# Selective scan: decay factors in three PSUM banks instead of eight SBUF buffers, C broadcasts in two banks, the second half's projections in one

### What is the reference?

```python
xn = x * rsqrt(mean(x * x) + EPS) * norm_scale
hidden, gate = split(xn @ in_w + in_b)
conv = silu(causal_conv4(hidden, conv_w) + conv_b)
ts, Bm, Cm = split(conv @ xproj_w, (64, 16, 16))
delta = softplus(ts @ dt_w + dt_b)
A = -exp(A_log)
def step(state, inp):
    h_t, d_t, g_t, B_t, C_t = inp
    dA = exp(A[None, :, :] * d_t[:, :, None])
    new = dA * state + d_t[:, :, None] * B_t[:, None, :] * h_t[:, :, None]
    y = einsum('bin,bn->bi', new, C_t) + D * h_t
    return new, y * silu(g_t)
out = scan(step) @ out_w + out_b
```

### What does the change do?

The decay factors go to PSUM banks 4 to 6 in a ring of three; their SBUF ring of eight is gone. The C broadcasts keep banks 2 and 3 (three banks before). The first half's projections keep banks 6 and 7; those of the second half take turns in bank 7, each waiting until the last is read out. The result of the first half is accumulated in bank 7, that of the second in bank 6. ScalarE's lead falls from three states to one, TensorE's from three to two, and the preparation of the second half is spread anew over the states. The number of instructions that do arithmetic and their shapes stay the same.

```diff
                     ("negA", [P, 2, SSM_N], FP32), ("ms", [P, SUP], FP32), ("ms2", [P, SUP], FP32))
-        ssm_buffers(REGION_C, REGION_D, ("bs", [P, 2, 2, W], FP32), ("dbu", [P, 6, W], FP32), ("da", [P, 8, W], FP32), ("yb", half, FP32))
+        ssm_buffers(REGION_C, REGION_D, ("bs", [P, 2, 2, W], FP32), ("dbu", [P, 6, W], FP32), ("yb", half, FP32))
         ssm_buffers(REGION_D, None, ("xT", [P, SSM_K - 1 + NT], FP32), ("zr", half, FP32), ("ez", half, FP32), ("lz", half, FP32))
...
-        YBANK, CBANK, TURN_BANK, PROD = banks[0:2], banks[2:5], banks[5], banks[6:8]
-        RESULT = PROD[0]
-        UNITS, ST_RING, SC_RING, DBU_RING, DA_RING, C_RING, HALVES = 2 * SSM_N, 4, 6, 6, 8, 3, NSUP
+        YBANK, CBANK, DABANK = banks[0:2], banks[2:4], banks[4:7]
+        PROD = (banks[6:8], (banks[7], banks[7]))
+        RESULT = (banks[7], banks[6])
+        UNITS, ST_RING, SC_RING, DBU_RING, DA_RING, C_RING, HALVES = 2 * SSM_N, 4, 6, 6, 3, 2, NSUP
         GROUP, GROUPS = 2, SSM_N // 2
...
-        PRODUCTS = (("c0", "c1", "g0", "g1", "ts", "bc", "dt0", "dt1"), ("c0", "c1", "ts", "bc", "dt0", "dt1", "g0", "g1"))
+        PRODUCTS = (("c0", "c1", "g0", "g1", "ts", "bc", "dt0", "dt1"), ("c0", "c1", "ts", "dt0", "dt1", "bc", "g0", "g1"))
...
         SSM_BESIDE = {
-            "tensor": ([("norm", 1, -1), ("c0a", 1, 0), ("c0b", 1, 0), ("c1a", 1, 1), ("c1b", 1, 2), ("ts", 1, 5), ("bc", 1, 6), ("dt", 1, 8)],
-                       [("g", 1, 1), ("result", 0, 4), ("open", 1, 7), ("open", 3, 9), ("open", 7, 12)]),
-            "scalar": ([("xn", 1, -3), ("norm", 1, -1), ("c0", 1, 3), ("c1", 1, 5), ("silu0", 1, 5), ("ts", 1, 7), ("bc", 1, 8), ("dt", 1, 10), ("exp", 1, 10), ("mid", 1, 11), ("ln", 1, 11)],
-                       [("g", 1, 3), ("open", 1, 8), ("open", 2, 9), ("silu1", 1, 10), ("open", 4, 11), ("open", 7, 14)]),
-            "vector": ([("rest", 1, 9), ("low", 1, 13), ("sum", 1, 13), ("du", 1, 13)],
+            "tensor": ([("norm", 1, -1), ("c0a", 1, 0), ("c0b", 1, 1), ("c1a", 1, 2), ("c1b", 1, 3), ("ts", 1, 5), ("dt0", 1, 6), ("dt1", 1, 7), ("bc", 1, 8)],
+                       [("g0", 1, 1), ("g1", 1, 2), ("result", 0, 4), ("open", 1, 7), ("open", 3, 9), ("open", 7, 12)]),
+            "scalar": ([("xn", 1, -1), ("norm", 1, -1), ("c0", 1, 2), ("c1", 1, 4), ("silu0", 1, 4), ("ts", 1, 6), ("dt0", 1, 7), ("dt1", 1, 8), ("exp", 1, 8), ("ln", 1, 9), ("bc", 1, 9), ("mid", 1, 11)],
+                       [("g0", 1, 2), ("g1", 1, 3), ("open", 1, 8), ("open", 2, 9), ("silu1", 1, 10), ("open", 4, 11), ("open", 7, 14)]),
+            "vector": ([("rest", 1, 10), ("low", 1, 12), ("sum", 1, 12), ("du", 1, 12)],
                        [("result", 0, 6), ("open", 0, 6), ("open", 4, 10), ("open", 5, 12), ("open", 6, 13)]),
...
                         e.wait_ge(s_last, SSM_N)
-                    V.tensor_tensor_scan(D["st"][:, u % ST_RING, :], D["da"][:, u % DA_RING, :], D["dbu"][:, u % DBU_RING, :],
+                    V.tensor_tensor_scan(D["st"][:, u % ST_RING, :], DABANK[u % DA_RING][:, :], D["dbu"][:, u % DBU_RING, :],
                                          D["last"][:, 2 * n + blk:2 * n + blk + 1] if c % 2 else 0.0,
...
                     ready(product(c, what))
-                    S.activation(D["ts"][:, :], PROD[0][0:SSM_R, :], ACT.Copy).then_inc(s_evac, 1)
+                    S.activation(D["ts"][:, :], PROD[c][0][0:SSM_R, :], ACT.Copy).then_inc(s_evac, 1)
                 elif what == "bc":
...
                     e.wait_ge(s_low, c)
-                    S.activation(D["bc"][0:96, c % 2, :], PROD[1][0:96, :], ACT.Copy)
-                    S.activation(D["v0"][:, :], PROD[1][0:96, :], ACT.Copy).then_inc(s_evac, 1)
-                elif what == "dt":
+                    S.activation(D["bc"][0:96, c % 2, :], PROD[c][1][0:96, :], ACT.Copy)
+                    S.activation(D["v0"][:, :], PROD[c][1][0:96, :], ACT.Copy).then_inc(s_evac, 1)
+                elif what in ("dt", "dt0", "dt1"):
                     e.wait_ge(s_delta, 2 * c)
-                    for k in range(2):
+                    for k in range(2) if what == "dt" else (int(what[2]),):
                         ready(product(c, "dt0") + k)
                         if c:
-                            S.activation(D["zr"][:, k, :], PROD[k][:, :], ACT.Relu, bias=ssm_dt_b[:, k:k + 1])
-                        S.activation(D["ez"][:, k, :], PROD[k][:, :], ACT.Abs, bias=ssm_dt_b[:, k:k + 1]).then_inc(s_evac, 1)
+                            S.activation(D["zr"][:, k, :], PROD[c][k][:, :], ACT.Relu, bias=ssm_dt_b[:, k:k + 1])
+                        S.activation(D["ez"][:, k, :], PROD[c][k][:, :], ACT.Abs, bias=ssm_dt_b[:, k:k + 1]).then_inc(s_evac, 1)
                 elif what == "exp":
...
                         e.wait_ge(s_scan, u + 1 - DA_RING)
-                    S.activation(D["da"][:, u % DA_RING, :], D["delta"][c % 2][:, blk, :], ACT.Exp,
+                    S.activation(DABANK[u % DA_RING][:, :], D["delta"][c % 2][:, blk, :], ACT.Exp,
                                  scale=D["negA"][:, blk, n:n + 1]).then_inc(s_da, 1)
...
             e.sem_inc(xT_ready, NSUP)
-            ssm_order("scalar", prep, opening, 3, front, back)
+            ssm_order("scalar", prep, opening, 1, front, back)
...
                         e.wait_ge(m_xadd, ahead[0].sup0 + 1)
-                    ln_tensor(e, c + ln0, TURN_BANK if c else MISC)
+                    ln_tensor(e, c + ln0, MISC)
                     e.sem_inc(s_prod, 1)
...
                         e.wait_ge(s_evac, turned(c) + 1)
-                        e.wait_ge(s_evac, product(c, f"c{k}") - 1)
+                        e.wait_ge(s_evac, product(c, f"c{k}") - (0 if c else 1))
                     for tap in taps:
-                        last = T.matmul(PROD[k][:, :], ssm_cw[:, tap, k * P:(k + 1) * P], xT(tap), start=(tap == 0), stop=(tap == SSM_K - 1))
+                        last = T.matmul(PROD[c][k][:, :], ssm_cw[:, tap, k * P:(k + 1) * P], xT(tap), start=(tap == 0), stop=(tap == SSM_K - 1))
                     if taps[-1] == SSM_K - 1:
...
                     return
-                if what == "dt":
+                if what[0] == "d":
                     e.wait_ge(s_evac, product(c, "ts") + 1)
-                for blk in range(2):
+                for blk in (int(what[-1]),) if what[-1] in "01" else range(2):
                     name = what if what in PRODUCTS[c] else what + str(blk)
-                    if name == what and blk:
+                    if name in ("ts", "bc") and blk:
                         break
                     at = product(c, name)
-                    e.wait_ge(s_evac, at - 1)
-                    if what == "g":
-                        last = T.matmul(PROD[blk][:, :], ssm_in_w[:, (2 + blk) * P:(3 + blk) * P], xT(SSM_K - 1), start=True, stop=True)
+                    e.wait_ge(s_evac, at - (0 if c else 1))
+                    if name[0] == "g":
+                        last = T.matmul(PROD[c][blk][:, :], ssm_in_w[:, (2 + blk) * P:(3 + blk) * P], xT(SSM_K - 1), start=True, stop=True)
                     elif what == "ts":
...
                         for k in range(2):
-                            last = T.matmul(PROD[0][0:SSM_R, :], ssm_xproj[:, k, 0:SSM_R], D["cv"][c % 2][:, k, :],
+                            last = T.matmul(PROD[c][0][0:SSM_R, :], ssm_xproj[:, k, 0:SSM_R], D["cv"][c % 2][:, k, :],
                                             start=(k == 0), stop=(k == 1))
...
                         for k in range(2):
-                            last = T.matmul(PROD[1][0:96, :], ssm_xbc[:, k, :], D["cv"][c % 2][:, k, :], start=(k == 0), stop=(k == 1))
+                            last = T.matmul(PROD[c][1][0:96, :], ssm_xbc[:, k, :], D["cv"][c % 2][:, k, :], start=(k == 0), stop=(k == 1))
                     else:
-                        last = T.matmul(PROD[blk][:, :], ssm_dt_w[:, blk * P:(blk + 1) * P], D["ts"][:, :], start=True, stop=True)
+                        last = T.matmul(PROD[c][blk][:, :], ssm_dt_w[:, blk * P:(blk + 1) * P], D["ts"][:, :], start=True, stop=True)
                     last.then_inc(s_prod, 1)
...
                 return
-            ssm_order("tensor", prep, opening, 3, front, back)
+            ssm_order("tensor", prep, opening, 2, front, back)
             prep("result", HALVES - 1)
...
```

More of the change, by code:

```diff
@@ L1620, in prep @@
                         e.wait_ge(s_evac, product(0, "dt0") + blk + 1)
-                        V.tensor_scalar(D["zr"][:, blk, :], PROD[blk][:, :], ssm_dt_b[:, blk:blk + 1], 0.0, ALU.add, ALU.max).then_inc(s_zr, 1)
+                        V.tensor_scalar(D["zr"][:, blk, :], PROD[0][blk][:, :], ssm_dt_b[:, blk:blk + 1], 0.0, ALU.add, ALU.max).then_inc(s_zr, 1)
                 elif what == "du":
@@ L1646, in prep @@
                     at = slice(c * SUP, (c + 1) * SUP)
-                    V.tensor_tensor(X[:, at, :], X[:, at, :], RESULT[:, :].rearrange("p (k c) -> p k c", k=SUP),
```

(15 more changed lines are left out.)

### Where does the old version spend its time?

How to read it: one execution, slowest core, us unless ns; L and a number is a source line. 1 busy time by engine, 2 the same in 40 slices (tenths; PEclk the granted TensorE clock), 3 DMA queues, 4 the chain that set the end, 5 groups by cost and what they waited for, 6 DMA issues and landing times. The chain is left out here.

```text
span 671.0 us, 6420 instructions; the slowest of 8 cores (665.7 to 671.0 us)
## 1 busy us (share of the span) xinstructions
PE 477.7 (71%) x1785; PEld 306.7 (46%) x1785; DVE 462.9 (69%) x1023; ACT 297.5 (44%) x503; POOL 321.3 (48%) x258
## 2 busy tenths in 40 slices
PE   0656979989466899997286643757577895696376
PEld 0344767767125677763132211233145673343254
DVE  4258788874424657743899999999966874846455
ACT  0454655436201576648636534336206454322234
POOL 1141565655351356733797787859503462100115
PEclk9986999989656799999599986797778796755579
DMA  7560423220010433310221011101003210000031
GB/s 158 119 158 14 151 78 82 87 87 16 2 31 0 126 102 122 104 58 2 67 91 63 33 63 40 54 31 64 0 3 107 86 57 2 0 1 0 0 96 46
DMA packets 35831, 40.32 MB, mean 60 GB/s; under 512 B 14239, under 2 KB 21660, under 8 KB 35796
## 3 DMA queue, kind: packets, MB, share of 16 engines
q1 hardware_dynamic: 35796, 39.92, 19.9%
HBM read 39.27 MB, written 0.64 MB: 59 GB/s over the span
## 5 line engine op out<-in xcount | busy, mean ns | idle before, releaser
L929 POOL TENSOR_TENSOR mlp_hl<-mlp_h,mlp_hh 128x512 fp32r<-128x512 f32 x95 | 122.4, 1290 | 123.1 <-ACT mlp_hh L873 122.3
L1736 POOL TENSOR_TENSOR ssm_dbu<-ssm_du,ssm_bs 128x512 f32<-128x512 f32 x64 | 116.4, 1844 | 19.0 <-DVE ssm_st L1667 14.9
L945 PE MATMUL bank<-mlp_xh,f_hi 128*128 128x512 f32 x182 | 81.3, 447 | 9.2 <-DVE mlp_h L806 4.3
L873 ACT ACTIVATE mlp_hh<-mlp_h 128x512 fp32r<-128x512 f32 x95 | 59.9, 631 | 58.1 <-PE bank L947 43.6
L1929 PE MATMUL bank<-ssm_sc,ident 128*128 128x512 f32 x128 | 74.3, 713 | 4.3 <-DVE ssm_y L1655 4.3
L794 DVE SCALAR_TENSOR_TENSOR bank<-bank,bu_sb,mlp_sil 128x512 f32<-128x512 f32 x64 | 48.4, 757 | 41.0 <-ACT mlp_sil L885 38.1
L946 PE MATMUL bank<-mlp_xl,f_hi 128*128 128x512 f32 x182 | 75.6, 415 | 0.0
L947 PE MATMUL bank<-mlp_xh,f_lo 128*128 128x512 f32 x182 | 75.4, 414 | 0.0
L806 DVE TENSOR_TENSOR mlp_h<-bank,mlp_wb 128x512 f32<-128x512 f32 x88 | 60.8, 691 | 8.5 <-DMA mlp_wb<-mlp_rows 2.7
L1832 ACT ACTIVATE ssm_da<-ssm_delta,ssm_negA 128x512 f32<-128x512 f32 x64 | 44.0, 716 | 45.6 <-DVE ssm_st L1667 29.9
L885 ACT ACTIVATE mlp_sil<-bank,bg_sb 128x512 f32<-128x512 f32 x64 | 43.8, 684 | 32.5 <-PE bank L947 32.4
(11 more groups left out here) (444 smaller groups left out, 917.2 us busy)
## 6 DMA issues: line engine op xcount, KB each, us to landing
mlp_wb<-mlp_rows SPq DMA_DIRECT2D x128, 128.0 KB, 2.9
ssm_bs<-ssm_rows SPq DMA_DIRECT2D x16, 512.0 KB, 3.7
mlp_wb<-mlp_rows SPq DMA_DIRECT2D x24, 256.0 KB, 3.3
st<-in_L_ffn_w SPq DMA_DIRECT2D x3, 512.0 KB, 5.8
st<-in_L_ffn_Wg SPq DMA_DIRECT2D x2, 512.0 KB, 8.6
st<-in_L_ffn_Wu SPq DMA_DIRECT2D x2, 512.0 KB, 10.7
st<-in_L_ffn_Wd SPq DMA_DIRECT2D x2, 512.0 KB, 7.8
X<-in_L_attn_a_x SPq DMA_DIRECT2D x1, 512.0 KB, 4.4
```

What stands on the lines that cost most here:

```text
L873: nc.scalar.activation(D["hh"][:, b, :], D["h"][:, b, :], ACT.Copy).then_inc(m_hh, 1)
L929: nc.gpsimd.tensor_tensor(D["hl"][:, b, :], D["h"][:, b, :], D["hh"][:, b, :].bitcast(FP32), ALU.subtract).then_inc(m_hl, 1)
L945: nc.tensor.matmul(dst, weights(k, q, 0), hi, start=start, stop=False)
L1736: G.tensor_tensor(D["dbu"][:, u % DBU_RING, :], D["du"][c % 2][:, blk, :], D["bs"][:, g % 2, n % GROUP, :], ALU.mult).then_inc(s_dbu, 1)
```

### What were the times without the change?

| what | value |
|---|---|
| median of 3 runs | 680.63 us (671.89, 680.63, 682.49) |
| span of the profiled execution, slowest core (core 3) | 671.0 us, all cores 665.7 to 671.0 |
| median core of die 0 and of die 1 | 669.8 us, granted clock 0.822; 669.0 us, 0.816 |
| busy, share of the span | TensorE 71%, VectorE 69%, ScalarE 44%, GpSimd 48% |
| scan stage on core 3, first scan to last product with C | 328.8 to 492.8 us |

### What was predicted before the run?

The prediction took VectorE as the bound where the change acts, its scans slowed by GpSimd. From 680.6 us it took off 31 for the scans and added 5 for stalls, giving 655 us, range 645 to 667.

### Faster or slower?

Change in run time: -4.4%.

The kernel takes 645.70 us (median of 4 runs, 644.59 to 648.71) against 676.96 us before (median of 4 runs, 671.89 to 682.49). The ratio is 0.9557, with a 95% interval from 0.9494 to 0.9619: faster by 4.4%. It compares fast executions alone: one of the four of each kernel, 648.71 and 682.49 us, was in the chip's slower state. In the profiled executions the slowest core went from 671.0 to 644.3 us, and the median cores of the two dies from 669.8 and 669.0 to 638.9 and 638.6 us, at granted clocks of 0.829 and 0.826, hardly other than before.

What follows compares the result with a forecast made beforehand.

Steps and rivals of the forecast that it cites:

- VectorE set the pace: Where the change acts, VectorE's 64 scans (109.0 us) and 64 products with C stand back to back, 1.5 us idle before scans.
- GpSimd held up the scans: On VectorE, GpSimd slows two SBUF operands: a pair of scans takes 4.42 us beside it, 2.45 us with it idle.
- 64 scans fall from 109.0 to 78 us: VectorE's scans, one operand in a bank, run undisturbed at 1.22 us each: 31 us less, all on the path.
- the rival: GpSimd slows the scan as before; the 31 us stay away, stalls remain, about 686 us; no chance of its own given.
- GpSimd's multiply shortens too: GpSimd's multiply, 1.84 us in the mean, should shorten and fit under the new 3.7 us per state.
- the stalls: VectorE waits from ScalarE's shorter lead, the norm, the next layer's opening and the single projection bank: 3 to 8 us together.
- 4.3 us of slack: Products, two scans, products, less one factor, against about 5 us that Silu, table loads and an eviction keep ScalarE.
- about 75% of the stage: TensorE, busy about 60% of the stage before, would be at about 75%, so its work mostly fits.
- The single bank: The single projection bank was named as one of several causes of VectorE stalls, 3 to 8 us together.
- The sum: Whole kernel: 680.6 - 31 + 5 = 655 us, from the time before, the scans' gain and the added stalls.
- the starting point: The time of the kernel before from which the forecast started, 680.6 us.

### Why was the prediction right in direction and mechanism, and where its sum was off?

**Right: VectorE set the pace, and GpSimd held up the scans.** The forecast was that a scan with two SBUF operands is slowed by GpSimd and one with an operand in a PSUM bank is not, so that 64 scans fall from 109.0 to 78 us. They fell to 76.7 us. This is the main cause of the gain: with the factors put back into SBUF and everything else of the change kept, the kernel took 674.5 us, as long as before (ratio 1.0018, interval 0.9991 to 1.0045), and its scans 1.74 and 1.76 us in the mean, against 1.21 and 1.27 with the factors in PSUM banks. With GpSimd's multiply cut to one column in the kernel before, the scans ran at 1.21 us in the median with both operands in SBUF, and the kernel took 640.9 us.

**Right: the rival falls.** It said that GpSimd would go on slowing the scan, which still reads one SBUF tile and writes one, and that the kernel would take about 686 us. After the change no scan of the profiled core took more than 1.29 us, also while GpSimd multiplied 13 times in a row. With a second SBUF operand given to the product behind the scan instead, the product rose from 0.67 to 1.21 us in the mean, the scans stayed at 1.21, and the kernel took 670.9 us in a single execution.

The page "SBUF — State Buffer" of the Trainium skill (section "Who interferes with whom") says that a VectorE instruction with two SBUF inputs contends with a GpSimd instruction that reads SBUF, its second input coming through a read interface that the two share; these three runs agree with it. The section "SBUF: two separate sides" of that page of the Trainium skill says that the one that starts first keeps the shared ports for its whole instruction. The trace agrees roughly: in the kernel before, while GpSimd was never idle, a scan took 2.2 us and the multiply beside it 2.2 us, undisturbed they take 1.2 and 1.27. Strictly one after the other they would need 2.5 us, so they take turns, but about 0.3 us of each turn overlap.

**Right: GpSimd's multiply shortens too,** from 1.84 to 1.27 us, and the two multiplies of a state, 2.5 us, fit in its 3.4 to 3.5 us.

**Off: the stalls, expected at 3 to 8 us and put at 5.** On the profiled core they were 8.1 us, and 5.2 to 10.5 over the eight cores. The forecast set about 5 us of ScalarE's work for the Silu against 4.3 us of slack, which leaves 0.7. That step missed: VectorE waited 4.16 us there, on every core. What it left out was that ScalarE first stood 2.87 us for the second convolution, and with a lead of one state had no further factor written meanwhile. The convolution was late because TensorE had no time for it. The forecast had TensorE at about 75% of the stage and took that for a fit; it was 73% (62% before), but 100% in the 20 us around this place, where half a convolution, the broadcast of C and the sums of one state took 3.66 us and VectorE's state 3.43. The single bank was free 0.6 us before TensorE, without a pause, came to it, so it did not cause this wait. With that preparation put one state later the wait was 1.16 us and the kernel took 640.8 us (ratio to before 0.9509, against 0.9557; the intervals overlap). With the factors in SBUF, where the states around this place take 4.5 to 5.5 us, the same lead and the same bank cost only 0.5 us: a faster bottleneck uses up the slack of the others.

That the sum of 5 us lies so near to the 5.2 to 5.7 us of four cores is therefore in part luck: it was meant for several small stalls, and came as one large and two small ones. On the other four cores, 7.6 to 10.5 us, TensorE's clock also fell to half after it had stood 3.4 us in the large wait, and a second wait of 1.6 to 3.5 us followed. The forecast had no term for that.

**Left out: the rest of VectorE's work with two SBUF operands.** The sum counted the scans alone. The sums and differences of the delta preparation and others of that kind met GpSimd as well and became about 4.5 us shorter (four of them from 1.19 to 0.69 us each).

**The sum.** It gave 655 us, and 645.7 came. The largest part of the 9.3 us is the starting point: the three runs known then had a median of 680.6, with a fourth it is 677.0, and 13 later ones have 674.0, so that 3.7 to 6.7 us come from there. The instructions left out are about 4.5, the scans 1.3 more than forecast, and the stalls of the profiled core 3.1 the other way. With 674.0 as the start the terms come to 9.4 us, but no closer than 2 us should be read into this, since the profiled core gained 28.7 us in the stage and 26.7 in all. The two errors inside the sum, stalls 3.1 us too small and gains 5.8 us too small, partly cancel, which is luck. The time stayed inside the range of 645 to 667 by less than 1 us.

### What carries over to other kernels?

Where VectorE and GpSimd run side by side, compare the longest and the shortest of one form of VectorE instruction: a median of 1.71 us over a shortest of 1.19 us, beside a neighbour with one bank operand that never varies (0.65 to 0.68 us), marks waiting that the profile books as busy time. Count every VectorE instruction with two SBUF operands in such a stretch, not only the costliest, and move one operand of the costliest to a PSUM bank. Then look again at the leads: what another engine prepares a state ahead had slack by the old length of a state, and an in-order engine that stands for a third one gives that slack away, so its pieces belong where their input is already there. Do not judge the third engine by its share of the whole stage: 73% on average was 100% just where the others waited for it.

### What did the runs show of the hardware?

- A scan of 128x512 fp32 takes as long from a bank and a tile as from two tiles when GpSimd is away: 1207 and 1208 ns in the median, with a column tile as start value 1274 and 1268. A product of the same shape takes 674 ns. The page "DVE: opcode table, instruction layouts, handler registers and perf-mode slots" of the Trainium skill (its passage "Feedback") says that the scan program runs at half throughput; the trace roughly agrees, with a scan 1.8 times as long as a product.
- ScalarE writes a decay factor into a bank in 687 ns and into SBUF in 714 to 718: the move costs it nothing.
- The same program waits differently on each core of one execution: in the kernel after, VectorE's waits for decay factors were 5.2, 10.5, 5.7, 8.1, 5.4, 7.6, 5.3 and 10.2 us on cores 0 to 7. Cores 1, 3, 5 and 7 are those on which TensorE's clock fell from 2.4 to 1.2 GHz (granted clock 0.50 to 0.58 over 7 to 7.5 us on cores 1, 3 and 7, 0.60 over 3.5 us on core 5) after it had stood idle for 3.4 us; on the other four it stood as long and kept its clock. With the preparation one state later the waits lay between 3.2 and 3.7.
